# Turning plain edges once and multiplying the inverse degrees on G's free axis

## The diff under test

`edges` is turned once, without Dn. The picked products go to GpSimd, into two further blocks of `adj_sb`, and one reduction of VectorE over four blocks gives row sums and picked sums together. Dn, which lies one number per partition, is stored to a row in device memory at the end of a step and read back, spread over all partitions, in the middle of the next one; VectorE multiplies it in as it takes G out of PSUM, in place of ScalarE's copy. `edges` and `dn` have two slots.

```diff
@@ sync
+            def store_dn(i, c):
+                slot = c % 2
+                sp.wait_ge(s_dn, nth(i, c))
+                sp.dma_start(dn_rows[slot].rearrange("g p -> p g"), dn[:, slot]).then_inc(s_dn_row[slot], 16)
+            def spread_dn(i, c):
+                slot = c % 2
+                sp.wait_ge(s_dn_row[slot], loads(i, c))
+                row = dn_rows[slot:slot + 1].to_broadcast([P, 2, P])
+                sp.dma_start(dn_wide[:, slot], row).then_inc(s_dn_wide[slot], 16)
+            store_dn(0, 0)
             load_adj(0, 2)
+            spread_dn(0, 0)
             def step(i, c):
+                if is_step(i, c, 0):
+                    store_dn(0, 1)
                 load_adj(i, c + 3)
                 load_x(i, c + 2)
+                spread_dn(i, c + 1)
                 # ... store of out, pair c-3
+                store_dn(i, c + 2)
@@ gpsimd
+            def pick(i, c):
+                pool.wait_ge(s_adj_in[slot], 3 * loads(i, c))
+                pool.wait_ge(s_edges, nth(i, c))
+                nc.gpsimd.tensor_tensor(adj_sb[:, slot, 2:4], edges[:, slot], hub_sb[:, slot], ALU.mult)
                 # step: between inverse_root of rstd2 (c-3) and of rstd1 (c)
+                    pick(i, c + 2)
@@ scalar
-                nc.scalar.activation(edges_dn_t[:, :], ps_edn_t, ACT.Copy).then_inc(s_edn_t, 1)
+                nc.scalar.activation(edges_t[:, :], ps_edges_t[:, :, 0:P], ACT.Copy).then_inc(s_edges_t, 1)
-                    nc.scalar.activation(g_sb[:, c % 4], ps_g, ACT.Copy).then_inc(s_g, 1)
@@ vector
+            def mark_edges(i, c):
+                dve.wait_ge(s_adj_in[slot], 3 * loads(i, c))
+                nc.vector.tensor_scalar(edges[:, slot], adj_sb[:, slot, 0:2], 0.0, None, ALU.not_equal)
             def sum_adj(i, c):
-                nc.vector.tensor_reduce(sums[:, 0:2], a, AX.X, ALU.add)
-                for g in range(2):
-                    nc.vector.scalar_tensor_tensor(out=picked[:, g], in0=adj_sb[:, slot, g], scalar=0.0,
-                        in1=hub_sb[:, slot, g], op0=ALU.not_equal, op1=ALU.mult, accum_out=sums[:, 2 + g:3 + g])
-                nc.vector.tensor_scalar(edges[:, :], a, 0.0, None, ALU.not_equal)
+                dve.wait_ge(s_picked, nth(i, c))
+                nc.vector.tensor_reduce(sums[:, :], adj_sb[:, c % 2], AX.X, ALU.add)
-                nc.vector.tensor_tensor(edges_dn[:, :], edges[:, :], dn[:, :].unsqueeze(2).to_broadcast([P, 2, P]),
-                                        ALU.mult)
+            def scale_g(i, c):
+                dve.wait_ge(s_g_ps, nth(i, c))
+                dve.wait_ge(s_dn_wide[c % 2], loads(i, c))
+                nc.vector.tensor_tensor(g_sb[:, c % 4], ps_g.rearrange("p (g e) -> p g e", g=2), dn_wide[:, c % 2],
+                                        ALU.mult)
                 # step, after merge of pair c-3 and before pre1 of pair c
-                    scale_edges(i, c + 1)
+                    mark_edges(i, c + 2)
+                    scale_g(i, c)
@@ tensor
                 for g in range(2):
                     nc.tensor.transpose(ps_adj_t[:, g * P:(g + 1) * P], adj_n[:, g], ident[:, :])
-                    nc.tensor.transpose(ps_edn_t[:, g * P:(g + 1) * P], edges_dn[:, g], ident[:, :])
-                        last = mm(ps_g[:, g * P:(g + 1) * P], edges_be_t[:, g, :], edges_dn_t[:, g, :],
+                        last = mm(ps_g[:, g * P:(g + 1) * P], edges_be_t[:, g, :], edges_t[:, g, :],
```

More of the change, by code:

```diff
@@ L79, in gnn_hypergraph_kernel @@
         x_sb = sb("x_sb", [P, 2, 2, D])
-        adj_sb = sb("adj_sb", [P, 2, 2, P])
+        adj_sb = sb("adj_sb", [P, 2, 4, P])
         hub_sb = sb("hub_sb", [P, 2, 2, P])
@@ L85, in gnn_hypergraph_kernel @@
         recips = sb("recips", [P, 4])
-        dn = sb("dn", [P, 2])
-        picked = sb("picked", [P, 2, P])
-        edges = sb("edges", [P, 2, P], bf16)
+        dn = sb("dn", [P, 2, 2])
+        dn_wide = sb("dn_wide", [P, 2, 2, P])
+        edges = sb("edges", [P, 2, 2, P], bf16)
         adj_n = sb("adj_n", [P, 2, P])
-        edges_dn = sb("edges_dn", [P, 2, P])
         adj_t = sb("adj_t", [P, 2, P])
         adj_t_split = [sb(f"adj_t_{part}", [P, 2, 2, P], fp32r) for part in ("high", "low")]
-        edges_dn_t = sb("edges_dn_t", [P, 2, P])
+        edges_t = sb("edges_t", [P, 2, P])
         counts = sb("counts", [P, 2])
@@ L127, in gnn_hypergraph_kernel @@
         out_sb = sb("out_sb", [P, 2, 2, D])
+        dn_rows = nc.dram_tensor("dn_rows", [2, 2, P], fp32, kind="Internal").ap()
         bank = [ctx.enter_context(nc.psum_tensor(f"bank{i}", [P, 512], fp32)) for i in range(8)]
         ps_adj_t = bank[0][:, 0:2 * P]
-        ps_edn_t = bank[0][:, 2 * P:4 * P]
         ps_edges_t = bank[1][:, 0:2 * (P + 2)].rearrange("p (g e) -> p g e", g=2)
@@ L166, in gnn_hypergraph_kernel @@
         s_dn = sem("dn_ready")
-        s_prep = sem("prep_ready")
+        s_edges = sem("edges_ready")
+        s_picked = sem("picked_ready")
+        s_dn_row = [sem(f"dn_row_written{i}") for i in range(2)]
+        s_dn_wide = [sem(f"dn_wide_in{i}") for i in range(2)]
         s_adj_ps = sem("adj_transposed")
@@ L172, in gnn_hypergraph_kernel @@
         s_adj_lo = sem("adj_t_low_ready")
-        s_edn_t = sem("edges_dn_t_ready")
+        s_edges_t = sem("edges_t_ready")
         s_counts = sem("counts_ready")
@@ L287, in load_adj @@
                 if later(i, c, 2):
-                    sp.wait_ge(s_prep, nth(i, c - 2, 2, 1))
                     sp.wait_ge(s_adj_n, nth(i, c - 2, 2, 1))
-                sp.dma_start(adj_sb[:, slot], adj_d[UNROLL * i + c]).then_inc(s_adj_in[slot], 16)
+                sp.dma_start(adj_sb[:, slot, 0:2], adj_d[UNROLL * i + c]).then_inc(s_adj_in[slot], 16)
                 for g in range(2):
@@ L293, in load_adj @@
                     sp.dma_start(hub_sb[:, slot, g], row).then_inc(s_adj_in[slot], 16)
+            def store_dn(i, c):
+                slot = c % 2
+                sp.wait_ge(s_dn, nth(i, c))
+                with nc.allow_non_contiguous_dma(reason="128 numbers of each graph"):
+                    sp.dma_start(dn_rows[slot].rearrange("g p -> p g"), dn[:, slot]).then_inc(s_dn_row[slot], 16)
[4 more added lines that the diff above has]
+                sp.dma_start(dn_wide[:, slot], row).then_inc(s_dn_wide[slot], 16)
             def load_x(i, c):
@@ L318, in step @@
                     load_x(i, c + 2)
+                if live(i, c + 1):
+                    spread_dn(i, c + 1)
                 if live(i, c - 3):
@@ L321, in step @@
                     sp.dma_start(out_d[UNROLL * i + (c - 3)], out_sb[:, (c - 3) % 2]).then_inc(s_stored[(c - 3) % 2], 16)
+                if live(i, c + 2):
+                    store_dn(i, c + 2)
             run(sp, step)
@@ L349, in low_part @@
                 nc.gpsimd.tensor_tensor(low, full, high.bitcast(fp32), ALU.subtract).then_inc(s_low, 1)
+            def pick(i, c):
+                slot = c % 2
+                pool.wait_ge(s_adj_in[slot], 3 * loads(i, c))
+                pool.wait_ge(s_edges, nth(i, c))
+                nc.gpsimd.tensor_tensor(adj_sb[:, slot, 2:4], edges[:, slot], hub_sb[:, slot], ALU.mult)\
+                    .then_inc(s_picked, 1)
             def widen(wide, col):
@@ L361, in step @@
                 if is_step(i, c, 0):
+                    pick(0, 1)
                     widen(gamma_wide, gamma_col)
@@ L382, in step @@
                             .then_inc(s_x1_b2, 1)
+            pick(0, 0)
             pool.wait_ge(s_vectors_in, 16 * 4)
@@ L520, in centre_w2 @@
                     in1=w2g[:, :, 0:D], op0=ALU.mult, op1=ALU.add).then_inc(s_centred, 1)
-            def sum_adj(i, c):
[L524 to L527, removed]
-                for g in range(2):
[L529 to L534, removed]
+            def mark_edges(i, c):
+                slot = c % 2
+                dve.wait_ge(s_adj_in[slot], 3 * loads(i, c))
+                if later(i, c, 2):
+                    dve.wait_ge(s_adj_ps, nth(i, c - 2))
+                    dve.wait_ge(s_picked, nth(i, c - 2))
+                nc.vector.tensor_scalar(edges[:, slot], adj_sb[:, slot, 0:2], 0.0, None, ALU.not_equal)\
+                    .then_inc(s_edges, 1)
+            def sum_adj(i, c):
+                dve.wait_ge(s_picked, nth(i, c))
+                nc.vector.tensor_reduce(sums[:, :], adj_sb[:, c % 2], AX.X, ALU.add).then_inc(s_sums, 1)
             def invert_sums(i, c):
-                dve.wait_ge(s_sums, nth(i, c, 3, 2))
+                dve.wait_ge(s_sums, nth(i, c))
                 nc.vector.tensor_tensor(safe[:, :], sums[:, :], floors[:, :], ALU.max).then_inc(s_safe, 1)
@@ L542, in invert_sums @@
                 nc.vector.reciprocal(recips[:, :], safe[:, :]).then_inc(s_recips, 1)
-            def scale_edges(i, c):
                 dve.wait_ge(s_recips, nth(i, c))
-                nc.vector.scalar_tensor_tensor(out=dn[:, :], in0=sums[:, 2:4], scalar=0.0, in1=recips[:, 2:4],
```

(33 more changed lines are left out.)

## What the kernel has to compute

```python
x = layernorm(x + relu(concat([x, (adj @ x) / max(rowsum(adj), 1e-6)]) @ W.T))

def hypergraph_conv(x, W, b):              # per graph
    H  = (adj != 0)                        # "edges", 128 x 128
    w  = adj[0, :]                         # the first row: weight of each hyperedge ("hub")
    Dn = H @ w;        Dn = where(Dn > 0, 1 / Dn, 0)
    Be = H.sum(axis=0); Be = where(Be > 0, 1 / Be, 0)
    return Dn[:, None] * (H @ (Be[:, None] * (H.T @ (x @ W.T)))) + b

h   = layernorm(relu(hypergraph_conv(x, W1, b1))) * gamma + beta
out = layernorm(x + hypergraph_conv(h, W2, b2) + x)
```

## Baseline

| | before |
|---|---|
| median of 3 runs | 454.93 us (454.24 to 455.48) |
| the profiled execution's own time | 455.29 us, its span 453.4 us |
| TensorE (PE) busy | 432.0 us (95%) |
| VectorE (DVE) busy | 403.7 us (89%) |
| ScalarE (ACT) busy | 295.5 us (65%) |
| GpSimd (POOL) busy | 209.6 us (46%) |
| chain that ended last | PE 79%, DVE 11%, issue 4%, ACT 2%, DMA 2% |
| mean granted clock of TensorE | 0.997 of full speed |

### Its profile

One profiled execution on the slowest core, in us unless ns is written; L12 is line 12 of the kernel. 1 busy time (PEld: TensorE's weight loads), 2 busy tenths in 40 slices (PEclk: granted clock), 3 DMA queues, 4 the chain that ended last, 5 costly groups with the idle time before them and its releaser, 6 DMA issues.

```text
span 453.4 us, 10334 instructions
## 1 busy us (share of the span) xinstructions
PE 432.0 (95%) x3112; PEld 398.9 (88%) x3112; DVE 403.7 (89%) x1355; ACT 295.5 (65%) x715; POOL 209.6 (46%) x302
## 2 busy tenths in 40 slices
PE   2898999999999999999999999999999999999993
PEld 2777999999999999999999999999999999999992
DVE  2599899999999999999999999999999999999775
ACT  2565667666676766667676666767666777766572
POOL 1146444455554445555534555554455555445541
PEclk9999999999999999999999999999999999999998
DMA  7511112121212211131221212122111222210002
GB/s 166 101 48 47 48 48 62 52 66 59 69 46 69 69 44 61 57 69 46 69 69 43 65 55 69 46 69 69 49 60 54 69 51 65 71 48 23 25 26 69
DMA packets 38148, 27.13 MB, mean 60 GB/s; under 512 B 4208, under 2 KB 37616, under 8 KB 38128
## 3 DMA queue, kind: packets, MB, share of 16 engines
q1 hardware_dynamic: 38128, 26.89, 21.3%
HBM read 18.49 MB, written 8.39 MB: 59 GB/s over the span
## 4 chain that ended last, share of the span: by engine, by line
PE 79%; DVE 11%; issue 4%; ACT 2%; DMA 2%; POOL 1%; SPq 0%; DVEq 0%; POOLq 0%
PE bank L774 42%; PE bank L859 17%; PE bank L784 5%; PE bank L838 5%; PE bank L811 2%; PE bank L752 2%; PE bank L867 2%; DMA w_raw<-in_L_gnn_W_dram 2%; DVE picked L529 2%; PE bank L763 1%; PE bank L764 1%; ACT h L415 1%; DVE yb_low L582 1%; DVE stats L563 1%; DVE h_low L577 1%
## 5 line engine op out<-in xcount | busy, mean ns | idle before, releaser
L345 POOL TENSOR_TENSOR rstd<-veps,minus_half 128x2 f32<-128x2 f32 x64 | 44.9, 701 | 130.7 <-DVE veps L572 130.7
L415 ACT ACTIVATE h<-bank,b_col 128x256 f32<-128x256 f32 x128 | 53.5, 469 | 30.0 <-PE bank L774 30.0
L859 PE MATMUL bank<-w2c_high,h_high 128*128 128x258 f32 x256 | 68.4, 294 | 0.3 <-ACT h_high L419 0.3
L277 POOL TENSOR_TENSOR h_sq<-h_sq 128x256 f32<-128x256 f32 x62 | 44.5, 740 | 47.4 <-ACT h_sq L423 47.4
L859 PE MATMUL bank<-w2c_low,h_high 128*128 128x258 f32 x256 | 65.8, 283 | 0.0
L577 DVE TENSOR_TENSOR h_low<-h,h_high 128x512 fp32r<-128x512 f32 x64 | 44.3, 691 | 14.0 <-ACT h_high L419 12.2
L452 ACT ACTIVATE yb_high<-bank 128x256 fp32r<-128x256 f32 x64 | 24.5, 383 | 44.8 <-PE bank L774 44.8
L774 PE MATMUL bank<-u_t_high,w1t_high 128*128 128x256 f32 x256 | 50.7, 280 | 0.0
L774 PE MATMUL bank<-u_t_high,w1t_low 128*128 128x256 f32 x256 | 50.6, 279 | 0.0
L774 PE MATMUL bank<-u_t_low,w1t_high 128*128 128x256 f32 x256 | 50.5, 279 | 0.0
L859 PEld LDWEIGHTS bank<-w2c_high,h_high 128*128 128x128 f32 x256 | 48.7, 190 | 0.5 <-DVE q_sb L588 0.5
(11 more groups left out here) (102 smaller groups left out, 1191.7 us busy)
## 6 DMA issues: line engine op xcount, KB each, us to landing
x_sb<-in_x_dram SPq DMA_DIRECT2D x32, 256.0 KB, 4.5
out_dram<-out_sb SPq DMA_DIRECT2D x32, 256.0 KB, 2.2
adj_sb<-in_adj_dram SPq DMA_DIRECT2D x32, 128.0 KB, 2.1
hub_sb<-in_adj_dram SPq DMA_DIRECT2D x64, 64.0 KB, 4.1
w_raw<-in_L_gnn_W_dram SPq DMA_DIRECT2D x3, 512.0 KB, 4.4
b_rows<-in_L_gnn_b_dram SPq DMA_DIRECT2D x1, 128.0 KB, 4.2
b_col<-in_L_gnn_b_dram SPq DMA_DIRECT2D x1, 2.0 KB, 5.0
gamma_col<-in_L_gnn_gamma_dram SPq DMA_DIRECT2D x1, 2.0 KB, 5.7
```

What stands on the lines that cost most here:

```text
L277: ops.tensor_tensor(h_sq2[:, b], h_sq[:, 2 * b], h_sq[:, 2 * b + 1], ALU.add).then_inc(s_h_sq2, 1)
L345: nc.gpsimd.tensor_tensor(rstd, veps[:, :], minus_half[:, :], ALU.pow).then_inc(s_rstd, 1)
L415: nc.scalar.activation(h[:, m], z_banks(i, c)[b][:, (m % 2) * 2 * P:(m % 2 + 1) * 2 * P], ACT.Relu, bias=b1_col[:, m:m + 1]).then_inc(s_h, 1)
L859: mm(ps_q[g][:, 0:D + 2], h_split[part][:, m, g, :], w2c[other][:, m, :], start=((part, m, other) == (HIGH, 0, HIGH)), stop=((part, m) == ...
```

## On the chip

New time over old: 1.0101, so slower.

The changed kernel takes 458.24 us, the median of 6 runs (457.29 to 461.27), beside 454.7 us for the kernel before: a ratio of 1.0101, 95% interval 1.0074 to 1.0127. It is slower by 1%.

A forecast was written before the change was run, and what follows sets the result against it. TensorE was taken to set the loop's time, with a 0.28 us wait on VectorE per step. 454.9 - 7 (turns) - 5 (wait) + 1 (first step) = 444 us, 441 if the wait goes whole; predicted 443, range 438.5 to 448.5.

The forecast's parts named there:

- The row's store and its spread: Dn's store to device memory and its read back, claimed to have most of a step; no time given.
- The first step may lose 1 us: In the first step the spread follows the store at once; claimed cost at most 1 us, once.
- The strongest way to the other side: Row later than second product, VectorE stands before pre1: 0.5 us stall per step against 0.22 saved, 464 us; slower overall 0.05.
- Two turns removed: Two turns of edges_dn leave TensorE's chain, 0.11 us each: 0.22 us per step, 7 us over 32 steps.
- Two thirds of a wait of 0.28 us go: Second aggregation product's weight load waits on VectorE for yb's low part; two thirds gone in some 27 steps: 5 us.
- the 0.81 that was allowed: VectorE's sum, growing from 256 to 512 elements, was to go from 0.41 to at most 0.81 us.
- GpSimd's picking: The picked products moved to GpSimd were claimed to fall where it waits; no time given.

## Review

### Why the prediction was wrong

The prediction was 443 us, faster, from TensorE's and VectorE's work alone; the kernel took 458.2 us, beside 454.7 before.

**Main cause.** Dn lies one number per partition, and its store sends 256 single numbers of 4 bytes. That store takes 8 to 13 us to the issue of the read back (the spread) that waits for it, and beside it the loads are slow: loads of x took 7 to 9 us in the first steps, and a hub load (the first row of `adj`, spread) behind the first store 13 us. TensorE stood 23.1 us for loads of weights and x, 9.7 us before, and these 13.4 us more lie all in the first six steps, which lost 15.7 us. With nothing changed but one contiguous row of 1 KB (of ones, so that Dn does not reach G) stored in its place, TensorE stood 9.3 us for them and the kernel took 442.2 us: 16 us for the form of a 1 KB store.

- *"The row's store and its spread have most of a step."* This is the step that failed. It was taken for an ordinary small transfer, with no row behind it: in the kernel before no store gathers single numbers. The nearest rows there are three loads of 512 single numbers each (`b_col`, `gamma_col`, `beta_col`), which landed after 5.0, 5.7 and 5.9 us, and the third of them held SyncE's issue for 3.49 us; the prediction used none of them. In mid-run the step just held: the spread goes out 10 us after the store is issued, and a step still takes 12.67 us, as with the one-row store. In the first six steps it did not, and that the store slows the loads beside it had no term at all.
- *The first step may lose 1 us.* This term was mis-sized most. Six steps lost, not one: step 6 starts 15.7 us later than before, 17.7 us later than with the one-row store. In the first step pre1, VectorE's first work on the pair's first layer, starts at 31.98 us in place of 22.50 us: ahead of it VectorE stood 6.79 us for a hub load issued behind the store, and then 1.72 us for the spread, which left only when the 12.2 us of the store were over. TensorE stood 6.93 us for a weight matrix in the meantime. In steps 1, 3 and 5 it then waits for x, 1.48, 2.75 and 2.24 us: at 59.99 us a load is issued 9.1 us after its step began and lands 9.3 us later, while in mid-run it is issued 6.4 us after (238.25 to 244.69) and TensorE does not wait for it.
- *The clock.* These waits cost twice. Between 25 and 45 us the granted clock is 0.84 of full in the mean of its two levels, 2.4 and 1.2 GHz, and the 30 products that take 3.52 us at 114 us took 5.00 us at 99.9 us, at a granted clock of 0.68, where TensorE had just stood for a load of x. With the one-row store the clock is 1.00 between 25 and 45 us, and between 45 and 110 us.
- *The strongest way to the other side: the row comes late, and VectorE stands before pre1 in each step, 464 us.* The store was named, the way it does harm was not. VectorE waited for the spread twice in all, 3.4 us. And with the store kept and nothing read back the kernel was as slow, 459.1 us, because the loads beside the store were late. The store on a queue of its own (ScalarE's) changed nothing either, 458.8 us: its packets took 1.0% of the DMA engines' time, but those of the other transfers rose from the 25.1% that they take beside the one-row store to 33.9%.
- *Two turns removed, 0.22 us per step, all of it on the path.* Right: with the turns put back into the one-row kernel a step went from 12.74 to 12.98 us, and the kernel to 448.3 us.
- *Two thirds of a wait of 0.28 us go, as VectorE is early.* It came out so: 0.20 us per step are left of the loop's gain when the turns are back, though that they are this wait is read from the timelines and not tested alone. VectorE's sum over 512 elements took 0.67 us, under the 0.81 that was allowed, and GpSimd's picking kept VectorE waiting once, for 1.2 us.

Sum of the loop: (13.18 - 12.77) x 25 steps = 10.3 us won behind step 6, against 15.7 us lost ahead of it. That is 5.4 us lost in the profiled executions, which are 6.0 us apart (461.24 and 455.29 us); the medians are 3.5 us apart.

What pages say of this: the Trainium skill, "DMA: Bandwidth & Descriptors", section "Rules for kernel authors", has it that a strided last dimension lowers to one descriptor per element. The trace agrees, as far as its packets show it: under 512 B there are 13424, and 4752 with the one-row store, 271 fewer for each of 32 stores of 256 numbers. Its section "Issuing engines are not separate DMA queues" says that DMAs issued by different engines run on the same DMA engines and interleave; the run with the store on ScalarE's queue agrees, with 458.8 us beside 458.2.

Open: why a packet beside such a store takes longer, when the store's own packets are so short; why the loads' issues and TensorE's waits are hit in the first steps alone, with the same store in every step (from 140 us on no pair of hub issues takes over 1.03 us, and up to 4.76 us before); and why 128 pieces of 8 bytes land in 3.5 us where 256 of 4 bytes take some 10. A repair in the kernel's own terms is shown in part: both graphs' numbers side by side in the row, 128 pieces of 8 bytes, gave 447.4 us.

### What to carry to other kernels

Before a value that lies one number per partition is sent through device memory, count the pieces of the store, not its bytes: here 1 KB in 256 pieces took some 10 us and slowed loads of 256 KB beside it, and laying the numbers so that each partition sends one longer piece gave back two thirds of the loss. Price a round trip twice, in mid-run and in the opening, where no earlier step covers it and where late loads here lowered TensorE's clock too. A forecast of engine work can be right to 0.05 us per step and still be lost to a transfer of which the profile has no row; look for the nearest row (here the three loads of single numbers, 5.0 to 5.9 us), or widen the range.

### What the runs showed of the hardware that was not expected

- A scattered store of 1 KB, 256 pieces of 4 bytes, took 8.0 to 13.0 us (median 9.6) from its issue to that of the read back which waits for it, and 128 pieces of 8 bytes landed in 3.5 us.
- It lengthened the packets of other transfers, issued from its own queue or from another (25.1% to 33.9% of the DMA engines' time for the same 31.1 MB), while its own packets took 1.0%. A load of 512 KB issued 0.5 us ahead of it reached TensorE after 12.7 us (13.56 to 26.22), and was in use within 5.6 us (13.49 to 19.03) in the kernel before.
- SyncE's issue of a hub load, 0.42 us in the median, stood up to 3.57 us in the first steps beside such stores, and 1.22 us at most with the one-row store.
